# The sparse mixing stage of a two-layer GNN and MoE kernel: three places in the order of its step

## The chip, the cores and the metric

One Trainium2 chip, one of its cores. The metric is the device time of the kernel in microseconds; lower is better.

## The reference

Two layers, each a graph network and a mixture of experts, with a residual around each: x is 3125 rows of 256 floats, with 50000 edges. The part that matters here is the second expert mix of layer 0 and the start of the second graph network:

```python
    moe = jnp.sum(topk_w[..., None] * sel, axis=2)   # two expert rows a token
    y = x + moe
    ... (y - mu) / jnp.sqrt(var + EPS) * gamma + beta
  x = x + that
  feat = _layernorm(x, axis=-1)
  h_self = feat @ W_self
  h_neigh = feat @ W_neigh
  h_sparse = _maxk(h_neigh, 32)        # the 32 largest of each row, the rest 0
  summed = segment_sum(h_sparse[src], dst)
  neigh = summed / max(deg, 1)
  x = x + h_self + neigh
```

## The kernel before, in words

The rows lie in 25 tiles of 128 rows. The kernel runs in stages with a barrier between them: sums over edges and the node network, routing, experts, then the stage of the change (`sparse_products`, from 781 to 957 us), then the second sums over edges, routing and experts. All is in 32-bit floats.

In `sparse_products` each engine runs its own list of steps (`tile_steps`, called by every engine with the lag of its last part). In step k a part with lag n works on tile k - n; all 25 tiles and the steps behind them are written out, since `peeled` is `IT`. Nothing but these lists and the semaphores sets the order. What a tile goes through:

- lag 0: ScalarE writes the tile's two gather indices and weights (`Mix.indices`, L2066 and L2067), GpSimd gathers two expert rows for each token (`Mix.gather`, L2072), SP loads the token's own row (`Mix.load_own`, L2078)
- lag 1: ScalarE scales the two (`Mix.scale`, L2085), GpSimd adds them and the own row in two sums (`Mix.add`, L2092 and L2094)
- lag 2: VectorE takes the statistics of that row and joins them (`myst`, `mymv`), ScalarE its deviation (`myrs`, L707), VectorE inverts it, centres and scales the row (L2258) and updates X (L2265, two tiles in SBUF), then takes the statistics of X
- lag 3: ScalarE's deviation of X (`mxrs`, L707), its inverse, and ScalarE's normalized row (L2172)
- lag 4: TensorE turns it (L604), ScalarE copies the turned row (`m0nT`, L2168), TensorE makes the dense product with both weights (`m0ps_d`, L2202) and adds X (L2203), ScalarE copies the neighbour half to `m0HD` (L2180) and the other half to X (L2181)
- lag 5: VectorE finds the largest 32 of the row in four rounds of MAX8 (L2226) and match-replace (L2233), which leaves struck places in `m0WK`
- lag 6: ScalarE makes a mask of them (L2164), GpSimd multiplies it with the row (L2132), SP stores the sparse row (L677), TensorE multiplies it with the dense part of the adjacency matrix, summed over all tiles (`m0ps_sum`, L2208)

Each engine takes its parts of a step in the order in which `step` has them, and waits at one before it goes on to the next. In VectorE's list the four rounds of lag 5 alternate with the parts of lags 2 and 3; it starts with MAX8 on `m0HD`. Buffers hold five tiles (`TU`).

Of the kernel before, what the change touches and what calls it, by code (L numbers as in the profile page):

```python
# [12 lines left out]
ALU = mybir.AluOpType  # L13
# [23 lines left out]
def build(nc, a, out):  # L37
# [5 lines left out]
    IT = T // TU  # L43
# [157 lines left out]
    with ExitStack() as ctx:  # L201
        def sb(name, shape, dt=F32, c=ctx):
            return c.enter_context(nc.sbuf_tensor(name, shape, dt))
# [6 lines left out]
        def sem(name):  # L210

            step_sems.append(nc.alloc_semaphore(name=name))
            return step_sems[-1]
# [380 lines left out]
        def tile_of(t3, t):  # L594

            return t3[:, ds(t, 1), :].rearrange("p a d -> p (a d)")

        def rows_of(dram, t):
            return dram[ds(t * P, P), :]
# [7 lines left out]
        def tile_steps(eng, step, most, peeled=1):  # L607

            def turn(i, u):
                def at(lag, with_round=False):
                    t = i * TU + u - lag
                    if isinstance(t, int) and not 0 <= t < T:
                        return None
                    return (t, (u - lag) % TU, i + (u - lag) // TU) if with_round else (t, (u - lag) % TU)
                step(at)

            for i in range(peeled):
                for u in range(TU):  # L620
                    turn(i, u)
            if peeled < IT:
                with eng.Fori(peeled, IT) as i:
                    for u in range(TU):
                        turn(i, u)
            for u in range(most):
                turn(IT, u)
# [21 lines left out]
        def wait_tile(eng, semaphore, t, ago=0, per=1):  # L649

            n = ((t.n if isinstance(t, Turn) else t) + 1 - ago) * per
            if not (isinstance(n, int) and n <= 0):
                eng.wait_ge(semaphore, n)
# [1443 lines left out]
        def sparse_products():  # L2097
            STRUCK = -2.0 ** 127
            with ExitStack() as c:
                H, N3 = (NR[:, k * TU:(k + 1) * TU, :] for k in range(2))  # L2100
                nT = sb("m0nT", [P, TU, K2, P], F32, c)
                HD = sb("m0HD", [P, TU, D], F32, c)
                WK = sb("m0WK", [P, TU, D], F32, c)
# [7 lines left out]
                y_norm, x_norm = Norm("my", c, eps5[:]), Norm("mx", c, eps5[:])  # L2111
                mixer = Mix("m0", c, NB0)
                S = {n: sem("M0" + n) for n in ("centred", "x_ready", "mean_ready", "n_ready", "turned", "nT_ready", "dense",
                                                "dense_in", "max8", "replaced", "masked", "sparse", "w_in", "summed", "one_set")}
# [3 lines left out]
                @block.gpsimd  # L2118
                def _(pool):
                    nc.gpsimd.memset(minus_one[:], -1.0).then_inc(S["one_set"], 1)  # L2120

                    def step(at):
                        if x := at(0):
                            mixer.gather(pool, *x)
                        if x := at(1, True):
                            t, s, r = x
                            wait_tile(pool, S["x_ready"], t, TU)
                            mixer.add(pool, nc.gpsimd, t, s, r, H[:, s, :])
                        if x := at(6):
                            t, s = x  # L2130
                            wait_tile(pool, S["masked"], t)
                            nc.gpsimd.tensor_tensor(WK[:, s, :], WK[:, s, :], HD[:, s, :], ALU.mult).then_inc(S["sparse"], 1)  # L2132

                    tile_steps(pool, step, 6, peeled=IT)

                @block.sync
                def _(sp):
                    def step(at):
                        if x := at(0):
                            mixer.load_own(sp, *x)  # L2140
                        if x := at(6):
                            t, s = x
                            wait_tile(sp, S["sparse"], t)
                            hs_stores.store(sp, rows_of(hs_dram, t), WK[:, s, :], s)

                    for k, name in enumerate(("L1_gnn_W_self", "L1_gnn_W_neigh")):
                        sp.dma_start(w_dense[:, :, k * D:(k + 1) * D], a[name].rearrange("(k p) n -> p k n", p=P)).then_inc(S["w_in"], 16)
                    hs_stores.begin(sp)
                    tile_steps(sp, step, 6, peeled=IT)
                    hs_stores.wait_all(sp)  # L2150

                @block.scalar
                def _(act):
                    def step(at):
                        if x := at(3):
                            x_norm.deviation(act, *x)
                        if x := at(0):
                            mixer.indices(act, *x)
                        if x := at(1, True):
                            mixer.scale(act, *x)  # L2160
                        if x := at(6):
                            t, s = x
                            act.wait_ge(S["replaced"], t * 4 + 4)
                            nc.scalar.activation(WK[:, s, :], WK[:, s, :], ACT.Relu, bias=minus_one[:], scale=-2.0 ** -126).then_inc(S["masked"], 1)  # L2164
                        if x := at(4):
                            t, s = x
                            wait_tile(act, S["turned"], t)
                            nc.scalar.activation(nT[:, s, :, :].rearrange("p k n -> p (k n)"), ps_n[:, 0:D], ACT.Copy).then_inc(S["nT_ready"], 1)  # L2168
                        if x := at(3):
                            t, s = x  # L2170
                            wait_tile(act, S["mean_ready"], t)
                            nc.scalar.activation(N3[:, s, :], tile_of(X, t), ACT.Identity, bias=mr[:, s:s + 1],  # L2172
                                                 scale=x_norm.inverse(s)).then_inc(S["n_ready"], 1)
                        if x := at(2):
                            y_norm.deviation(act, *x)
                        if x := at(4):
                            t, s = x
                            wait_tile(act, S["dense"], t)
                            wait_tile(act, S["sparse"], t, TU)
                            nc.scalar.activation(HD[:, s, :], ps_d[:, D:2 * D], ACT.Copy)  # L2180
                            nc.scalar.activation(tile_of(X, t), ps_d[:, 0:D], ACT.Copy).then_inc(S["dense_in"], 1)  # L2181

                    act.wait_ge(S["one_set"], 1)
                    tile_steps(act, step, 6, peeled=IT)
                    act.wait_ge(S["summed"], T)
                    for h in range(K2):
                        nc.scalar.activation(sumT[:, h, 0:DW], ps_sum[h][:, 0:DW], ACT.Copy)

                @block.tensor
                def _(pe):  # L2190
                    pe.wait_ge(S["w_in"], 32)

                    def step(at):
                        if x := at(4):
                            t, s = x
                            wait_tile(pe, S["n_ready"], t)
                            wait_tile(pe, S["nT_ready"], t, 1)
                            turn2(ps_n, N3[:, s, :], S["turned"])
                            wait_tile(pe, S["nT_ready"], t)
                            wait_tile(pe, S["dense_in"], t, 1)  # L2200
                            for k in range(K2):
                                nc.tensor.matmul(ps_d[:], nT[:, s, k, :], w_dense[:, k, :], start=(k == 0), stop=False)  # L2202
                            nc.tensor.matmul(ps_d[:, 0:D], ident[:], tile_of(X, t), start=False, stop=True).then_inc(S["dense"], 1)  # L2203
                        if x := at(6):
                            t, s = x
                            wait_tile(pe, S["sparse"], t)
                            for h in range(K2):
                                last = nc.tensor.matmul(ps_sum[h][:, 0:DW], WK[:, s, h * P:(h + 1) * P], tile_of(adj, t)[:, 0:DW],  # L2208
                                                        start=isinstance(t, int) and t == 0, stop=isinstance(t, int) and t == T - 1)
                            last.then_inc(S["summed"], 1)  # L2210

                    tile_steps(pe, step, 6, peeled=IT)

                @block.vector
                def _(dve):
# [233 lines left out]
```

## Time and profile before

| what | value |
|---|---|
| median of 3 runs | 1451.84 us |
| lowest and highest | 1451.36 and 1455.35 us |
| profiled execution, its own time | 1452.28 us |
| its span | 1450.4 us |
| TensorE busy over the span | 78% |
| VectorE, GpSimd, ScalarE | 55%, 52%, 29% |
| mean granted clock of TensorE | 0.878 |

Busy shares are averages over stages that are limited by different things; the stage of the change is an eighth of the span. The clock is the share of full speed that was granted: 1.00 is 2.4 GHz, 0.50 is 1.2 GHz. A timeline row has start and duration in microseconds, the engine, the line, and in brackets how long its engine had been idle before it and what ended that.

### The profile page before, as it was taken

What the parts mean: (1) busy time and instruction counts of PE and PEld (TensorE: products, weight loads), DVE (VectorE), ACT (ScalarE), POOL (GpSimd) and SP (SyncE); (2) the same over time, 40 slices, a digit from 0 to 9 for tenths busy, and PEclk for the clock granted to TensorE, in tenths of its full rate; (3) what the DMA queues carried; (4) which work ended last, traced back from release to release, by engine and by line L of the source; (5) the groups of instructions that cost most, each with busy time, mean ns of one, the idle gap of its engine ahead of it and who ended that gap; (6) DMA issues with size and microseconds to landing.
All of it is one profiled execution on the core that took longest, in us unless ns stands there. A gap on an engine that the chain in (4) does not pass through costs nothing. (4 is left out here: it accounts for less than half of the span.)

```text
span 1450.4 us, 27138 instructions
## 1 busy us (share of the span) xinstructions
PE 1125.4 (78%) x7229; PEld 962.6 (66%) x7230; DVE 797.2 (55%) x2652; ACT 418.2 (29%) x1306; POOL 761.0 (52%) x844
## 2 busy tenths in 40 slices
PE   1588998898997469999994777748888897488880
PEld 0488888887887259999994333337767786377670
DVE  7467788888555632111113799937776334733335
ACT  3201122221123134444443555540000011344330
POOL 6677777777500032222223677547667772077770
PEclk9989999999998579999997799965599895699995
DMA  5655555555400059999995232143333432333337
GB/s 180 174 143 140 142 142 151 139 145 137 113 12 12 14 184 347 350 352 351 352 339 167 62 91 89 57 154 108 104 98 110 116 114 77 122 123 95 97 98 270
DMA packets 186769, 220.01 MB, mean 152 GB/s; under 512 B 69103, under 2 KB 148503, under 8 KB 186382
## 3 DMA queue, kind: packets, MB, share of 16 engines
q1 hardware_dynamic: 148240, 125.81, 27.0%
q0 software_dynamic: 32352, 87.30, 20.6%
q10 hardware_dynamic: 6046, 5.40, 1.2%
q8 instruction: 53, 0.87, 0.2%
q14 instruction: 78, 0.64, 0.2%
HBM read 187.33 MB, written 32.19 MB: 151 GB/s over the span
## 5 line engine op out<-in xcount | busy, mean ns | idle before, releaser
L774 POOL DMA_INDIRECT O0G<-n_rows,src_tab x260 | 266.5, 1025 | 90.0 <-issue 88.2
L774 POOL DMA_INDIRECT O1G<-sparse_rows,src_tab x188 | 179.8, 956 | 77.4 <-issue 62.8
L1891 POOL DMA_INDIRECT e0xs<-token_rows,e0idx x64 | 60.5, 946 | 194.8 <-ACT e0idx L1978 192.8
L793 PE MATMUL O0ps_sums<-O0OH,O0G 128*128 128x80 f32 x1040 | 139.6, 292 | 17.0 <-DMA O0G<-n_rows,src_tab 14.3
L2032 DVE TENSOR_TENSOR e0ys<-e0ps_y,NR 128x256 f32<-128x256 f32 x64 | 27.2, 425 | 221.4 <-PE e0ps_y L1950 221.4
L793 PEld LDWEIGHTS O0ps_sums<-O0OH,O0G 128*128 128x128 f32 x1040 | 132.5, 206 | 22.3 <-issue 15.9
L793 PEld LDWEIGHTS O1ps_sums<-O1OH,O1G 128*128 128x128 f32 x752 | 118.0, 244 | 17.6 <-issue 15.3
L1936 PE MATMUL e0ps_h<-e0xT,e0W 128*128 128x128 f32 x1024 | 127.5, 279 | 2.2 <-DMA e0W<-in_L_ffn_w 2.2
L793 PE MATMUL O1ps_sums<-O1OH,O1G 128*128 128x80 f32 x752 | 118.8, 327 | 12.8 <-DMA O1G<-sparse_rows,src_tab 6.5
L1936 PEld LDWEIGHTS e0ps_h<-e0xT,e0W 128*128 128x128 f32 x1024 | 122.1, 195 | 2.4 <-DMA e0W<-in_L_ffn_w 2.4
L1950 PE MATMUL e0ps_y<-e0W,e0hidT 128*128 128x256 f32 x512 | 121.3, 380 | 0.0
L1992 ACT ACTIVATE e0hidT<-e0ps_h,b_cols 128x128 f32<-128x128 f32 x256 | 73.0, 368 | 94.6 <-PE e0ps_h L1936 94.6
L1950 PEld LDWEIGHTS e0ps_y<-e0W,e0hidT 128*128 128x128 f32 x512 | 92.9, 191 | 10.0
L1899 POOL DMA_INDIRECT e1xs<-token_rows,token x56 | 54.5, 972 | 49.6 <-POOLq L223 32.8
L2072 POOL DMA_INDIRECT m0Y<-expert_out,m0gidx x50 | 52.9, 1058 | 37.9 <-ACT m0gidx L2066 27.8
L2202 PE MATMUL m0ps_d<-m0w_dense,m0nT 128*128 128x512 f32 x100 | 55.0, 676 | 19.0 <-ACT m0nT L2168 19.0
L1447 PE MATMUL O0ps<-O0hT,w_mlp 128*128 128x128 f32 x400 | 61.2, 302 | 10.3 <-ACT O0hT L1422 10.3
L881 DVE TENSOR_TENSOR adj<-adj,O0ps_adj 128x200 f32 x132 | 47.9, 363 | 36.7 <-issue 15.8
L2296 ACT ACTIVATE O1nT<-O1ps_n 128x256 f32<-128x256 f32 x25 | 9.6, 383 | 202.0 <-PE O1ps_n L604 202.0
L1904 POOL DMA_INDIRECT placed_rows<-e1ys,dest x56 | 58.0, 1036 | 17.9 <-issue 13.1
L1408 ACT ACTIVATE O0yT<-O0ps,b_mlp 128x128 f32<-128x128 f32 x100 | 31.1, 362 | 122.2 <-PE O0ps L1447 122.0
L1447 PEld LDWEIGHTS O0ps<-O0hT,w_mlp 128*128 128x128 f32 x400 | 55.0, 212 | 11.9 <-ACT O0hT L1422 11.6
(372 smaller groups left out, 2423.8 us busy)
## 6 DMA issues: line engine op xcount, KB each, us to landing
e0W<-in_L_ffn_w SPq DMA_DIRECT2D x128, 512.0 KB, 5.8
O0EA<-in_edge_attr SPq DMA_DIRECT2D x97, 128.0 KB, 3.0
expert_out<-e0ys SPq DMA_DIRECT2D x64, 128.0 KB, 5.2
O0G<-n_rows,src_tab POOLq DMA_INDIRECT x260
e1W_all<-in_L_ffn_w SPq DMA_DIRECT2D x16, 256.0 KB, 6.1
n_rows<-NR SPq DMA_DIRECT2D x5, 640.0 KB
token_rows<-O0N SPq DMA_DIRECT2D x25, 128.0 KB, 2.9
m0own<-token_rows SPq DMA_DIRECT2D x25, 128.0 KB, 2.1
```

The lines of the kernel that those rows point to most:

```text
L774: pool.indirect_dma_start(out=self.G[:, s, k, :], out_offset=None, in_=self.rows_dram, in_offset=bass.IndirectOffsetOnAxis(ap=src_tab[:, g ...
L793: last = nc.tensor.matmul(self.ps[o % 2][0:rows.shape[1], half * P:half * P + WINDOW], rows, self.OH[:, h, k, 0:WINDOW], start=(k == 0), s ...
L881: nc.vector.tensor_tensor(window, window, self.ps[:, j * 256:j * 256 + AW].rearrange("p (t w) -> p t w", t=T), ALU.add).then_inc(self.adde ...
L1447: last = nc.tensor.matmul(ps_l[:, m * P:(m + 1) * P], w_mlp[:, l, k, m * P:(m + 1) * P], hT[:, s, k, :], start=(k == 0), stop=(k == K2 - 1))
L1891: pool.indirect_dma_start(out=xs[:, s, :], out_offset=None, in_=token_dram, in_offset=bass.IndirectOffsetOnAxis(ap=idx[:, s:s + 1], axis=0 ...
L1899: pool.indirect_dma_start(out=xs[:, b % BU, :], out_offset=None, in_=token_dram, in_offset=bass.IndirectOffsetOnAxis(ap=token[:, b:b + 1], ...
L1904: pool.indirect_dma_start(out=placed_dram, out_offset=bass.IndirectOffsetOnAxis(ap=dest[:, b:b + 1], axis=0), in_=ys[:, b % BU, :], in_off ...
L1936: last = nc.tensor.matmul(ps_h[:, s % 2, j * P:(j + 1) * P], W1[:, s, k, j * P:(j + 1) * P], xT[:, s, k, :], start=(k == 0), stop=(k == K2 ...
L1950: last = nc.tensor.matmul(ps_y[:, s % 2, 0:D], hidT[:, s, j, :], rows, start=(j == 0), stop=(j == FJ - 1))
L1992: last = nc.scalar.activation(hidT[:, s, j, :], ps_h[:, s % 2, j * P:(j + 1) * P], func, bias=b1_cols[:, ds(e * FJ + j, 1)])
L2072: pool.indirect_dma_start(out=self.Y[:, s, k, :], out_offset=None, in_=ys_dram, in_offset=bass.IndirectOffsetOnAxis(ap=self.idx[:, s, k:k ...
L2202: nc.tensor.matmul(ps_d[:], nT[:, s, k, :], w_dense[:, k, :], start=(k == 0), stop=False)
```

## The change

Three edits in the lists of `sparse_products`, with no instruction added or taken away:

1. TensorE's adjacency product moves from lag 6 to lag 7, and so does SP's store of the sparse row; both lists get one step more at the end.
2. On GpSimd the sparse row (lag 6) stands between the gathers (lag 0) and the two sums (lag 1), no longer behind the sums.
3. On ScalarE the row deviation (`y_norm.deviation`, lag 2) stands ahead of the copy of the turned row (lag 4) and the normalized row (lag 3), no longer behind them.

```diff
--- before.py
+++ after.py
@@ -2122,14 +2122,14 @@
                     def step(at):
                         if x := at(0):
                             mixer.gather(pool, *x)
+                        if x := at(6):
+                            t, s = x
+                            wait_tile(pool, S["masked"], t)
+                            nc.gpsimd.tensor_tensor(WK[:, s, :], WK[:, s, :], HD[:, s, :], ALU.mult).then_inc(S["sparse"], 1)
                         if x := at(1, True):
                             t, s, r = x
                             wait_tile(pool, S["x_ready"], t, TU)
                             mixer.add(pool, nc.gpsimd, t, s, r, H[:, s, :])
-                        if x := at(6):
-                            t, s = x
-                            wait_tile(pool, S["masked"], t)
-                            nc.gpsimd.tensor_tensor(WK[:, s, :], WK[:, s, :], HD[:, s, :], ALU.mult).then_inc(S["sparse"], 1)
 
                     tile_steps(pool, step, 6, peeled=IT)
 
@@ -2138,7 +2138,7 @@
                     def step(at):
                         if x := at(0):
                             mixer.load_own(sp, *x)
-                        if x := at(6):
+                        if x := at(7):
                             t, s = x
                             wait_tile(sp, S["sparse"], t)
                             hs_stores.store(sp, rows_of(hs_dram, t), WK[:, s, :], s)
@@ -2146,7 +2146,7 @@
                     for k, name in enumerate(("L1_gnn_W_self", "L1_gnn_W_neigh")):
                         sp.dma_start(w_dense[:, :, k * D:(k + 1) * D], a[name].rearrange("(k p) n -> p k n", p=P)).then_inc(S["w_in"], 16)
                     hs_stores.begin(sp)
-                    tile_steps(sp, step, 6, peeled=IT)
+                    tile_steps(sp, step, 7, peeled=IT)
                     hs_stores.wait_all(sp)
 
                 @block.scalar
@@ -2162,6 +2162,8 @@
                             t, s = x
                             act.wait_ge(S["replaced"], t * 4 + 4)
                             nc.scalar.activation(WK[:, s, :], WK[:, s, :], ACT.Relu, bias=minus_one[:], scale=-2.0 ** -126).then_inc(S["masked"], 1)
+                        if x := at(2):
+                            y_norm.deviation(act, *x)
                         if x := at(4):
                             t, s = x
                             wait_tile(act, S["turned"], t)
@@ -2171,8 +2173,6 @@
                             wait_tile(act, S["mean_ready"], t)
                             nc.scalar.activation(N3[:, s, :], tile_of(X, t), ACT.Identity, bias=mr[:, s:s + 1],
                                                  scale=x_norm.inverse(s)).then_inc(S["n_ready"], 1)
-                        if x := at(2):
-                            y_norm.deviation(act, *x)
                         if x := at(4):
                             t, s = x
                             wait_tile(act, S["dense"], t)
@@ -2201,7 +2201,7 @@
                             for k in range(K2):
                                 nc.tensor.matmul(ps_d[:], nT[:, s, k, :], w_dense[:, k, :], start=(k == 0), stop=False)
                             nc.tensor.matmul(ps_d[:, 0:D], ident[:], tile_of(X, t), start=False, stop=True).then_inc(S["dense"], 1)
-                        if x := at(6):
+                        if x := at(7):
                             t, s = x
                             wait_tile(pe, S["sparse"], t)
                             for h in range(K2):
@@ -2209,7 +2209,7 @@
                                                         start=isinstance(t, int) and t == 0, stop=isinstance(t, int) and t == T - 1)
                             last.then_inc(S["summed"], 1)
 
-                    tile_steps(pe, step, 6, peeled=IT)
+                    tile_steps(pe, step, 7, peeled=IT)
 
                 @block.vector
                 def _(dve):
```

On ScalarE, one step in the middle of the stage before the change; `myrs` is the row deviation, `m0nT` the turned row:

```order
L707 ACTIVATE mxrs<-mxmv,eps 128x1
L2066 ACTIVATE m0gidx<-slot 128x2
L2067 ACTIVATE m0w<-top_w 128x2
L2085 ACTIVATE m0Y<-m0Y,m0w 128x256 x2
L2164 ACTIVATE m0WK<-m0WK,m0minus_one 128x256
L2168 ACTIVATE m0nT<-m0ps_n 128x256
L2172 ACTIVATE NR<-X,m0mr,mxrs 128x256
L707 ACTIVATE myrs<-mymv,eps 128x1
L2180 ACTIVATE m0HD<-m0ps_d 128x256
L2181 ACTIVATE X<-m0ps_d 128x256
```

The same step of the changed kernel:

```order
L2164 ACTIVATE m0WK<-m0WK,m0minus_one 128x256
L707 ACTIVATE myrs<-mymv,eps 128x1
L2170 ACTIVATE m0nT<-m0ps_n 128x256
L2174 ACTIVATE NR<-X,m0mr,mxrs 128x256
L2180 ACTIVATE m0HD<-m0ps_d 128x256
L2181 ACTIVATE X<-m0ps_d 128x256
```

The row deviation has moved ahead of the copy of the turned row.

On GpSimd, two steps in the middle of the stage before the change; L2072 are the gathers, L2092 and L2094 the sums, L2132 the sparse row:

```order
L2072 DMA m0Y<-expert_out,m0gidx 128x256 x2
L2092 TENSOR_TENSOR NR<-m0Y,m0own 128x256
L2094 TENSOR_TENSOR NR<-m0Y,NR 128x256
L2132 TENSOR_TENSOR m0WK<-m0WK,m0HD 128x256
L2072 DMA m0Y<-expert_out,m0gidx 128x256 x2
L2092 TENSOR_TENSOR NR<-m0Y,m0own 128x256
```

And of the changed kernel, where the sparse row has the line L2128:

```order
L2072 DMA m0Y<-expert_out,m0gidx 128x256 x2
L2128 TENSOR_TENSOR m0WK<-m0WK,m0HD 128x256
L2092 TENSOR_TENSOR NR<-m0Y,m0own 128x256
L2094 TENSOR_TENSOR NR<-m0Y,NR 128x256
L2072 DMA m0Y<-expert_out,m0gidx 128x256 x2
L2128 TENSOR_TENSOR m0WK<-m0WK,m0HD 128x256
```

The first of the three products behind the gathers is now the sparse row. On TensorE the order within a step is the same, transposes, dense product, adjacency product; the last belongs to a tile one earlier, as the diff shows.

## Rows read from the trace of the kernel before

**Rows 1.** Waits from 780 to 960 us: who waited for whom, total us, times, longest.

```profile
PE m0ps_sum L2208 <- POOL m0WK L2132: 27.5, 20, 3.0
...
DVE myrs L711 <- ACT myrs L707: 1.7, 3, 0.6
```

**Rows 2.** Timeline of one step, 872 to 879 us: start, duration, engine, instruction.

```profile
872.23 0.29 ACT L707 ACTIVATE mxrs<-mxmv,eps 128x1 f32<-128x1 f32 x1 [0.34 <-DVE mxmv L703]
...
872.43 0.19 ACT L2066 ACTIVATE m0gidx<-slot 128x2 int32<-128x2 int32 x1
...
872.66 0.42 DVE L2226 MAX8 m0v<-m0HD 128x8 f32<-128x256 f32 x1
...
874.17 0.17 DVE L703 BATCH_NORM_AGGREGATE mymv<-myst 128x2 f32<-128x6 f32 x1
874.19 0.38 ACT L2168 ACTIVATE m0nT<-m0ps_n 128x256 f32<-128x256 f32 x1 [0.28 <-PE m0ps_n L604]
...
874.63 1.98 PE L2202 MATMUL m0ps_d<-m0w_dense,m0nT 128*128 128x512 f32 x4 [0.47 <-ACT m0nT L2168]
...
875.98 0.74 POOL L2092 TENSOR_TENSOR NR<-m0Y,m0own 128x256 f32<-128x256 f32 x1
...
876.08 0.94 DVE L2265 SCALAR_TENSOR_TENSOR X<-NR,myrs,X 128x256 f32<-128x256 f32 x1
...
877.36 0.38 ACT L2181 ACTIVATE X<-m0ps_d 128x256 f32<-128x256 f32 x1
...
878.62 0.42 DVE L2226 MAX8 m0v<-m0HD 128x8 f32<-128x256 f32 x1
```

**Rows 3.** Timeline, the step from 825.80: first sum and update of X.

```profile
828.68 0.73 POOL L2092 TENSOR_TENSOR NR<-m0Y,m0own 128x256 f32<-128x256 f32 x1
...
829.21 0.49 DVE L2265 SCALAR_TENSOR_TENSOR X<-NR,myrs,X 128x256 f32<-128x256 f32 x1
```

**Rows 4.** Timeline, VectorE: first and last of 18 step starts.

```profile
825.80 0.42 DVE L2226 MAX8 m0v<-m0HD 128x8 f32<-128x256 f32 x1
...
926.22 0.42 DVE L2226 MAX8 m0v<-m0HD 128x8 f32<-128x256 f32 x1
```

**Rows 5.** Timeline, two steps at the beginning of the stage.

```profile
805.49 0.43 DVE L2226 MAX8 m0v<-m0HD 128x8 f32<-128x256 f32 x1 [3.34 <-ACT X L2181]
...
806.29 0.37 ACT L2168 ACTIVATE m0nT<-m0ps_n 128x256 f32<-128x256 f32 x1
...
806.72 3.78 PE L2202 MATMUL m0ps_d<-m0w_dense,m0nT 128*128 128x512 f32 x4 [1.75 <-ACT m0nT L2168]
...
811.67 0.38 ACT L2181 ACTIVATE X<-m0ps_d 128x256 f32<-128x256 f32 x1
...
812.30 0.43 DVE L2226 MAX8 m0v<-m0HD 128x8 f32<-128x256 f32 x1 [0.76 <-ACT X L2181]
...
813.50 0.37 ACT L2168 ACTIVATE m0nT<-m0ps_n 128x256 f32<-128x256 f32 x1
```

**Rows 6.** A stretch: its length, busy time of PE, PEld, DVE, ACT, POOL, PEclk, DMA share, GB/s.

```profile
818.00:840.00 22.00, 15.90 (x46) 7.96 (x45) 19.12 (x75) 13.56 (x44) 14.57 (x17) 0.97 0.30 86
```

**Rows 7.** Timeline, TensorE in the stage's last steps: dense product and the next transposes.

```profile
932.83 1.98 PE L2202 MATMUL m0ps_d<-m0w_dense,m0nT 128*128 128x512 f32 x4 [0.73 <-ACT m0nT L2168]
...
936.37 0.38 PE L604 MATMUL m0ps_n<-ident,NR 128*128 128x128 f32 x2
```

**Rows 8.** Stretches outside the stage: idle TensorE, and what follows it.

```profile
70.50:72.40 1.90, 0.00 (x0) 0.00 (x0) 1.47 (x5) 0.00 (x0) 1.52 (x2) 1.00 0.87 196
72.50:76.00 3.50, 3.50 (x35) 3.36 (x35) 2.52 (x8) 0.00 (x0) 2.76 (x3) 1.00 0.57 154
537.00:539.00 2.00, 0.00 (x0) 0.00 (x0) 0.00 (x0) 1.31 (x6) 1.41 (x2) 1.00 1.04 384
539.60:542.90 3.30, 3.30 (x16) 3.21 (x15) 0.00 (x0) 0.38 (x2) 0.78 (x1) 0.50 1.07 365
543.00:546.00 3.00, 3.00 (x23) 2.80 (x22) 1.40 (x4) 1.13 (x5) 0.01 (x1) 1.00 1.03 344
```

## The prediction

> **What bounds the kernel now.** I read first the waits of the mixing stage (about 780 to 958 us), then one of its steps in the timeline, then the starts of all steps, then the stage's beginning and TensorE's clock elsewhere. The list of waits makes the adjacency product look like the trouble: it waits 27.5 us for GpSimd's sparse rows, and VectorE waits 1.7 us for the row deviation [rows 1]. Both figures are idle time of engines; whether they cost anything is seen in the step.
>
> A step begins where VectorE takes the largest eight of a new tile (MAX8 on m0HD): at 872.66, and next at 878.62, 5.96 us later [rows 2]. VectorE has only gaps of some tenths in between, so the step is as long as VectorE's work in it. One piece of that is not work: the update of X starts at 876.08 and takes 0.94 us. It starts 0.10 us after GpSimd's first sum (875.98) [rows 2]. In the step from 825.80 the sum had started 0.53 us ahead of the update, and that took 0.49 us [rows 3]. So a GpSimd instruction on two SBUF tiles that has just begun holds VectorE's two-tile update back by 0.45 us, and without it a step would be 5.51 us. From 825.80 to 926.22 there are 17 steps in 100.42 us, 5.91 us each [rows 4]: nearly all are of the kind with the collision.
>
> What starts GpSimd's instruction then? ScalarE writes the gather's indices at 872.43, right behind the deviation that waited for VectorE [rows 2]; two gathers follow, and then the first sum. GpSimd follows VectorE at a fixed distance, which is why the collision comes back each step.
>
> **The change part by part.**
>
> *Adjacency product one step later (lag 7).* TensorE no longer stands between GpSimd and the transposes. The 27.5 us [rows 1] go, but in this step ScalarE's copy m0nT, which waited 0.28 us for the transposes, leads to X at 877.36, over a microsecond ahead of the MAX8 that needs it [rows 2]. That hides the gain: worth 0 in the steady steps. The lag-7 store on SP and the one extra step at the end hold only work that is ready or waits for the last sparse row as before: 0. The weight loads and four matmuls per tile are the same in number.
>
> *Sparse row between gathers and sums.* GpSimd runs the same instructions. The sparse product takes the place where the first sum stood; it too reads two 128x256 tiles, and its mask is ready early. So the collision stays, with another partner: 0, bounded by 0.45 us per step each way. The sums end one instruction later, 0.74 us by the length of such a row [rows 2]. Their reader is VectorE's row statistics in the next step, and GpSimd's three products from 875.98 on end near 878.2, before that step begins at 878.62: 0; were this cover gone, the statistics would wait by at most the 0.74.
>
> *Row deviation first.* VectorE's join of the row statistics starts 1.51 us into the step and takes 0.17 [rows 2]. ScalarE now stops at the deviation until then, and only afterwards copies the transposes. A deviation and what follows it start 0.20 us apart (872.23, 872.43), so the copy m0nT starts at 1.70 + 0.20 = 1.90 us into the step instead of 1.53. From there it is a closed loop: 0.44 to the dense product, 2.73 to the copy of X, 0.38 for that copy [rows 2], 0.25 from its end to the next MAX8 (811.67 + 0.38 to 812.30) [rows 5]: 5.70 us. That is 0.26 under the 5.96, so it is hidden at full clock; without the collision it would be the bound, at 5.70 instead of 5.51. Some steps of the 17 escape the collision now (100.42 against 17 x 5.96 = 101.32, 0.90 less); they would gain less. I put +0.4, between 0 and +0.9; and +0.4 for the last two steps with a deviation, which have no gathers (0.2 each).
>
> *The beginning.* Here TensorE is at 1.2 GHz: the mean clock from 818 to 840 is 0.97 [rows 6], so 0.03 x 22 x 2 = 1.3 us of it are still slow, until 819.3. The steps at 805.49 and 812.30 are 6.81 us apart, and VectorE waits for X; the path from dense product to X takes 4.95 us there (806.72 to 811.67) against 2.73. m0nT starts 0.80 and 1.20 us into these steps [rows 5]. It will be 1.90: +1.1 and +0.7, 1.8 together. If the clock rises when it did, the dense product of the second step, begun at 815.7 (1.8 after 813.9), has run 3.6 of its 4.95 us by then; the other 1.35 take 1.35 x 2.73 / 4.95 = 0.75, which gives back 0.6: **+1.2**. If the clock rises a step earlier, 0; if a step later, 1.8 + 2.22 - 0.26 = 3.8.
>
> *TensorE's gap.* This is the cost I think decides. Today its idle time in a step lies in two pieces: 0.47 us before the dense product [rows 2], and the wait for GpSimd before the adjacency product, 27.5 us in 20 waits, 1.4 each [rows 1]. With the product free of its wait, dense, adjacency and transposes run in one piece. The tail shows that piece: from 932.83 to 936.37 + 0.38, 3.92 us [rows 7]. In a step it runs from 1.90 + 0.44 = 2.34 to 6.26, and the next dense product starts at 5.96 + 2.34 = 8.30: **one gap of 2.04 us** in each step. That is longer than either piece now. Elsewhere there are six gaps of 1.9 to 2.2 us at 2.4 GHz, the first at 70.50 and the last at 537.00. After four the clock stayed, as from 72.50; after two it fell to 1.2 GHz, as from 539.60 to 542.90, and was back at 543.00 [rows 8]. So I take a fall in one of three steps, 5.7 of 17. A fall lasts 3.3 us at least, in which half the work is lost: 1.65 at most, less the 0.26 of slack, 1.4; where a part of it covers the adjacency product, for which nobody waits, less. Between 0 and 1.4 I take 1.2, as the low stretch begins near the dense product: 5.7 x 1.2 = **+6.8**.
>
> The sum: 1.2 + 6.8 + 0.4 + 0.4 = +8.8. The profiled execution took 1452.28 us (span 1450.4), 0.44 over the median of 1451.84; 1452.28 + 8.8 - 0.44 = **1460.6 us**. A measurement of this kernel can tell 0.3%, 4.4 us, from no change.
>
> **The rivals.**
>
> *No falls, collision stays.* The gap is harmless, as four of six were. Left are 1.2 + 0.8: 1453.8 us, no change. For it: TensorE works without a stop for the 3.9 us around each gap. Against it: two of six.
>
> *The collision goes.* The sum starts only 0.10 us ahead of the update. If the sparse product starts that little later, VectorE goes first. From the point where the two change places, a step is 5.70 us by ScalarE's loop, 17 x 5.70 = 96.9 against 100.4, and TensorE's gap shrinks to 1.78 us, with fewer falls: 1451.84 + 1.2 + 0.4 - 3.5 = 1449.9, no change. Against it: gathers and indices keep their places, and at the beginning, where VectorE waited for X, the order was the same.
>
> *The same, with the shorter step.* If ScalarE's loop is shorter than I work out, a step can reach 5.51: 93.7 against 100.4, so 1451.84 + 1.2 - 6.7 = 1446.3 us, **faster**. It needs m0nT 0.2 us earlier than the join allows, so I give it little.
>
> *A fall in every step.* 17 x 1.2 = 20.4 in place of 6.8: 1474.2. Against it: a slow step fills the following gap.
>
> The Trainium skill, TensorE: Matmul & The Clock Gate, section "A second HAM failure mode: psum-queue depth-cycling", says that frequent short idles between groups of matmuls can send the clock down and up again and again; that is this rival, and the trace agrees only in part, since four of its six such gaps passed without a fall. The section "HAM oscillation — how this bites in real kernels" has it for waits of 3 to 5 us (its figure), longer than the gap here; by that the first rival would hold, yet the fall at 539.60 came after less.
>
> **How the numbers follow.** Chances: falls in some steps 0.50, in every step 0.05, no falls with the collision 0.22, collision gone at 5.70 a step 0.13, the shorter step 0.10. Slower is 0.55, within 0.3% 0.22 + 0.13 = 0.35, faster 0.10. The likeliest case alone runs from three falls and an early clock at the start (3.6 + 0.8: 1456, against the median) to one fall in every second step (8.5 x 1.4 = 11.9, with 2.0 more: 1466). The range takes in the two cases of no change, 1450 to 1466, and leaves out the shorter step and the fall in every step.
>
> **What would show it.** Right: MAX8 to MAX8 still 5.96 us in most steps, the update of X still 0.94 us, now right behind the sparse product; m0nT 1.9 us into the step; one TensorE gap of about 2 us in place of two; stretches with a clock of 0.5 between 830 and 930, and steps of 7 us and more there; the wait of the adjacency product for GpSimd gone. Wrong: the clock at 1.0 throughout, or an update of 0.49 us with steps of 5.7 us or less. Another stage that differs by over 2 us would be outside all of it.

## The result, and the profile after

| | before | after |
|---|---|---|
| median of 10 runs each | 1452.12 us | 1468.07 us |
| lowest and highest | 1447.17 and 1459.18 us | 1459.19 and 1471.55 us |
| profiled execution, its own time | 1452.28 us | 1472.53 us |
| its span | 1450.4 us | 1470.6 us |
| mean granted clock of TensorE | 0.878 | 0.874 |

The changed kernel is slower: ratio 1.0099, with a 95% interval of 1.0075 to 1.0123, or 14.4 us; the medians lie 15.95 us apart. That is clear of the noise, and under 2%. The sign was predicted; the time, 1468.07 us, lies above the range of 1450 to 1466.

Where the time lies in the two profiled executions (step starts: MAX8 on `m0HD`, [rows 4] and [rows 5] of before, and the rows below):

| stretch of the stage | before | after | more | predicted |
|---|---|---|---|---|
| first MAX8 to the fourth | 20.31 | 21.44 | 1.13 | 1.2 |
| the 17 steps from there | 100.42 | 112.16 | 11.74 | 6.8 + 0.4 |
| from there to the last MAX8 | 20.43 | 22.46 | 2.03 | 0.4 |
| these together | 141.16 | 156.06 | 14.90 | 8.8 |

From the first index write to the first MAX8 it is 24.70 us against 24.54. The rest of the execution differs by 1.9 us ahead of these and 3.3 us behind them. The changed code is not the cause of the 3.3: from the last MAX8 to the first gather of the next stage (L774) it is 13.63 us in after and 13.64 in before. From the last MAX8 to the end of the span it is 503.7 us in before, 507.0 in after, and 504.6 to 509.4 in the profiled executions of the ten kernels below; the profiled execution of after is itself 4.5 us over its median. By the prediction's last sign, another stage that differs by over 2 us, the 3.3 us lie outside it.

Timeline of after, VectorE, starts of the first, the fourth, the 21st and the last tile: start, duration, engine, instruction, and in brackets the idle time before and what ended it.

```profile
807.53 0.43 DVE L2226 MAX8 m0v<-m0HD 128x8 f32<-128x256 f32 x1 [4.27 <-ACT X L2181]
...
828.97 0.43 DVE L2226 MAX8 m0v<-m0HD 128x8 f32<-128x256 f32 x1 [1.55 <-ACT X L2181]
...
941.13 0.42 DVE L2226 MAX8 m0v<-m0HD 128x8 f32<-128x256 f32 x1
...
963.59 0.42 DVE L2226 MAX8 m0v<-m0HD 128x8 f32<-128x256 f32 x1
```

Now two neighbouring steps, from 867.35 and from 873.32, in the timeline of after. They answer to [rows 2].

```profile
867.35 0.43 DVE L2226 MAX8 m0v<-m0HD 128x8 f32<-128x256 f32 x1 [1.93 <-ACT X L2181]
867.41 0.38 PE L604 MATMUL m0ps_n<-ident,NR 128*128 128x128 f32 x2
...
869.27 0.36 ACT L2170 ACTIVATE m0nT<-m0ps_n 128x256 f32<-128x256 f32 x1
...
869.68 1.98 PE L2202 MATMUL m0ps_d<-m0w_dense,m0nT 128*128 128x512 f32 x4 [1.89 <-ACT m0nT L2170]
...
870.68 0.73 POOL L2128 TENSOR_TENSOR m0WK<-m0WK,m0HD 128x256 f32<-128x256 f32 x1
870.77 0.94 DVE L2265 SCALAR_TENSOR_TENSOR X<-NR,myrs,X 128x256 f32<-128x256 f32 x1
...
871.94 1.45 PE L2208 MATMUL m0ps_sum<-adj,m0WK 128*128 128x384 f32 x4
...
872.42 0.38 ACT L2181 ACTIVATE X<-m0ps_d 128x256 f32<-128x256 f32 x1
...
873.23 0.38 PE L604 MATMUL m0ps_n<-ident,NR 128*128 128x128 f32 x2
...
873.32 0.42 DVE L2226 MAX8 m0v<-m0HD 128x8 f32<-128x256 f32 x1
...
875.73 3.64 PE L2202 MATMUL m0ps_d<-m0w_dense,m0nT 128*128 128x512 f32 x4 [2.12 <-ACT m0nT L2170]
...
880.16 0.38 ACT L2181 ACTIVATE X<-m0ps_d 128x256 f32<-128x256 f32 x1
...
880.91 0.43 DVE L2226 MAX8 m0v<-m0HD 128x8 f32<-128x256 f32 x1 [1.44 <-ACT X L2181]
```

The first step is as predicted: 5.97 us long, the update of X at 0.94 us, begun 0.09 us after the sparse product, which has taken the first sum's place; `m0nT` 1.92 us in; dense product, adjacency product and transposes in one piece, and behind them one gap: 2.12 us here, 2.04 or 2.05 in seven of the 17 steps, and 1.89 or 1.90 in six of those that follow a fall. In the second step the dense product takes 3.64 us, not 1.98; the copy of X starts 6.84 us into the step, not 5.07, and VectorE waits 1.44 us for it. The step is 7.59 us long.

Windows of after over these and the steps around them: length, busy time of PE, PEld, DVE, ACT and POOL, PEclk, DMA share, GB/s.

```profile
841.80:862.30 20.50, 13.00 (x42) 6.91 (x41) 18.93 (x74) 12.24 (x41) 14.61 (x16) 1.00 0.26 78
862.30:865.70 3.40, 3.40 (x5) 1.34 (x6) 2.87 (x11) 0.31 (x1) 3.28 (x4) 0.50 0.36 116
865.70:875.90 10.20, 6.19 (x22) 3.50 (x21) 7.96 (x32) 6.39 (x22) 6.09 (x8) 1.00 0.23 67
875.90:879.30 3.40, 3.40 (x5) 1.32 (x6) 3.16 (x11) 0.27 (x1) 3.16 (x4) 0.50 0.42 121
879.30:889.60 10.30, 6.37 (x22) 3.58 (x21) 8.27 (x33) 6.61 (x22) 6.16 (x7) 1.00 0.22 65
889.60:893.00 3.40, 3.40 (x6) 1.46 (x5) 3.09 (x11) 0.04 (x1) 2.92 (x4) 0.50 0.45 139
```

The clock falls to 1.2 GHz (0.50) for 3.4 us at 838.4, 862.3, 875.9, 889.6, 903.2, 916.9 and 930.5, seven times in the 17 steps, and once more at 944.2, in the last steps. From 862.3 on it is every second step. The stretch at 838.4 begins 1.1 us behind the start of a dense product, the other seven 0.1 to 0.7 us behind it (875.73 and 875.9 above).

The list of waits of before, from 780 to 960 us, where TensorE waits for `m0nT`: who waited for whom, total, times, longest. It stands beside the first line of [rows 1].

```profile
PE m0ps_d L2202 <- ACT m0nT L2168: 19.0, 25, 3.0
```

The list of waits of after, from 780 to 985 us:

```profile
PE m0ps_d L2202 <- ACT m0nT L2170: 49.8, 25, 3.0
...
DVE m0v L2226 <- ACT X L2181: 18.6, 12, 4.3
...
PE m0ps_sum L2208 <- POOL m0WK L2128: 3.0, 1, 3.0
```

The wait that the change was to remove is gone, 27.5 us down to 3.0. TensorE waits for `m0nT` in one piece instead (19.0 us before, 49.8 now), and VectorE, the bound, now waits for the copy of X.

### The profile page after: what moved, and what is told of

Read it like the earlier page. It is cut to its first block and busy times, and to the rows that moved or that the text cites. A ratio compares the mean times of both kernels' runs of the same rounds, so it can differ in the third digit from the quotient of the medians.

```text
span 1470.6 us, 27138 instructions
## 1 busy us (share of the span) xinstructions
PE 1128.8 (77%) x7229; PEld 963.9 (66%) x7230; DVE 799.1 (54%) x2652; ACT 416.8 (28%) x1306; POOL 768.0 (52%) x844
## 5 line engine op out<-in xcount | busy, mean ns | idle before, releaser
L774 POOL DMA_INDIRECT O0G<-n_rows,src_tab x260 | 271.1, 1043 | 90.0 <-issue 87.5
L774 POOL DMA_INDIRECT O1G<-sparse_rows,src_tab x188 | 179.9, 957 | 79.5 <-issue 62.7
L2202 PE MATMUL m0ps_d<-m0w_dense,m0nT 128*128 128x512 f32 x100 | 65.6, 791 | 49.8 <-ACT m0nT L2170 49.8
L2072 POOL DMA_INDIRECT m0Y<-expert_out,m0gidx x50 | 53.6, 1072 | 48.7 <-ACT m0gidx L2066 38.8
L2202 PEld LDWEIGHTS m0ps_d<-m0w_dense,m0nT 128*128 128x128 f32 x100 | 20.1, 222 | 72.6 <-ACT m0nT L2170 56.4
```

The source lines that it names most:

```text
L774: pool.indirect_dma_start(out=self.G[:, s, k, :], out_offset=None, in_=self.rows_dram, in_offset=bass.IndirectOffsetOnAxis(ap=src_tab[:, g ...
L2072: pool.indirect_dma_start(out=self.Y[:, s, k, :], out_offset=None, in_=ys_dram, in_offset=bass.IndirectOffsetOnAxis(ap=self.idx[:, s, k:k ...
```

## The experiments

The theory: edit 1 pushes TensorE's idle time together into one gap in each step; the clock falls behind some of these gaps; edit 3 starts the copy `m0nT` later and so takes away the slack that would hide most of a fall; the falls make the loss. The rivals: the loss is ScalarE's later copy alone, or GpSimd's new order and the collision alone, each at full clock. The gap is that of a step that no fall disturbs. "Falls" below are counted in each kernel's own profiled execution, in the 17 steps from the fourth MAX8 on; times are medians of 5 to 12 runs beside runs of the kernel before on the same chip.

| kernel | edits | gap ahead of the dense product | m0nT into the step | falls | the 17 steps | ratio, 95% interval |
|---|---|---|---|---|---|---|
| before | none | 0.47 us | 1.53 us | 0 | 100.42 us | |
| E1 | 1 | 2.04 | 1.15 | 5 | 103.58 | 1.0015 [0.9993, 1.0037] |
| E2 | 3 | 0.84 | 1.92 | 0 | 101.28 | 1.0012 [0.9994, 1.0029] |
| E3 | 2 | 1.63 | 1.15 | 0 | 101.18 | 0.9996 [0.9974, 1.0018] |
| E9 | 1, 2 | 2.04 | 1.15 | 5 | 103.04 | 1.0021 [1.0006, 1.0037] |
| E5 | 1, 3 | 2.04 | 1.92 | 5 | 107.60 | 1.0093 [1.0068, 1.0117] |
| after | 1, 2, 3 | 2.04 | 1.92 | 7 | 112.16 | 1.0099 [1.0075, 1.0123] |
| E4 | 1, 2, 3, gap filled | 0.74 | 1.92 | 0 | 101.63 | 1.0011 [0.9988, 1.0033] |

Each count is of one execution, and some of these lie off their kernel's median: E3's and E5's 5.9 us under it, E9's 6.1 and after's 4.5 us over it. The mean granted clock over all runs of each kernel bears the counts out. It is 0.869 in after, 0.872 in E5, 0.873 in E1 and 0.874 in E9, the four with the gap of 2.04 us; it is 0.880 in E2, 0.881 in E3 and 0.882 in E4, and 0.879 to 0.880 in the runs of the kernel before beside them.

**E1, the product one step later alone.**

```diff
-                        if x := at(6):
+                        if x := at(7):
                             t, s = x
                             wait_tile(pe, S["sparse"], t)
```

(The same on SP, and one step more at the end of both lists.)

> Only the first edit: adjacency product and store at lag 7; GpSimd's and ScalarE's orders as before. Theory (the clock falls in the gap): dense, adjacency product and transposes still run in one piece of 3.9 us, so the gap of 2.0 us a step and the clock stretches of 0.5 between 830 and 930 us are there without the other two edits. As ScalarE copies the turned row some 0.7 us earlier, a fall costs less than the 1.5 us of the changed kernel, about 0.8: 1455 to 1461 us. Rival (the row deviation that ScalarE waits for is the price): about 1452 us, clock 1.0 throughout.

Measured: 1455.81 us. The timeline of E1, one gap, TensorE and VectorE:

```profile
836.47 0.38 PE L604 MATMUL m0ps_n<-ident,NR 128*128 128x128 f32 x2
838.89 3.44 PE L2202 MATMUL m0ps_d<-m0w_dense,m0nT 128*128 128x512 f32 x4 [2.04 <-ACT m0nT L2168]
...
844.06 0.43 DVE L2226 MAX8 m0v<-m0HD 128x8 f32<-128x256 f32 x1 [0.69 <-ACT X L2181]
```

The gap and the falls are there with edit 1 alone, yet this fall makes VectorE wait only 0.69 us, and the step from 837.33 is 6.73 us long; the five such steps are 5.99 to 6.73 us long. `m0nT` starts 0.77 us earlier than in after, so a large part of each fall is hidden.

**E2, the row deviation first alone.**

```diff
+                        if x := at(2):
+                            y_norm.deviation(act, *x)
                         if x := at(4):
...
-                        if x := at(2):
-                            y_norm.deviation(act, *x)
```

> Only the third edit: row deviation ahead of the copy of the turned row. Theory: the adjacency product still waits for GpSimd, so TensorE's idle time stays in two pieces of under 1 us, the clock stays at 1.0 from 830 to 930 us and the steps at 5.96 us; only the slow beginning and the tail cost: about 1454 us. Rival (the deviation is the price): 1464 us or more, with steps well over 5.96 us at full clock.

Measured: 1455.69 us; the clock is at 1.00 from 817.6 to 933.4, with one fall behind that, in the last steps. The product still waits for GpSimd and cuts TensorE's idle time in two, 0.84 and 0.93 us. A copy at 1.92 us, at full clock, is nearly free: the first rival falls.

**E3, the sparse row between gathers and sums alone.**

```diff
+                        if x := at(6):
+                            t, s = x
+                            wait_tile(pool, S["masked"], t)
...
                         if x := at(1, True):
```

> Only the second edit: sparse row between gathers and sums, product still at lag 6. Theory: the sparse row is ready about 4.1 us into the step, when the dense product ends, so the product follows it without a gap, all idle time of TensorE is again one piece of 2.0 us and the clock falls as in the run of the first edit alone: 1455 to 1461 us. Rivals (only the lag matters, or only the deviation): about 1452 us, clock 1.0.

Measured: 1453.20 us, and my expectation of falls missed. Windows of E3 from the rise at the start to the end of the steps, then one step of TensorE:

```profile
812.40:945.40 133.00, 93.33 (x270) 45.38 (x269) 120.57 (x458) 70.77 (x223) 85.93 (x97) 1.00 0.25 75
```

```profile
833.23 0.59 PE L2203 MATMUL m0ps_d<-X,ident 128*128 128x256 f32 x2
833.97 1.56 PE L2208 MATMUL m0ps_sum<-adj,m0WK 128*128 128x384 f32 x4
835.36 0.38 PE L604 MATMUL m0ps_n<-ident,NR 128*128 128x128 f32 x2
837.38 1.98 PE L2202 MATMUL m0ps_d<-m0w_dense,m0nT 128*128 128x512 f32 x4 [1.63 <-ACT m0nT L2168]
```

The product still has to wait a little for the sparse row (its start is 0.74 us behind that of the addition of X; 0.43 in after), and so the gap is 1.63 us, not 2.04. With 1.63 us in nearly every step, and 2.31 us once, the clock never fell in this execution.

**E9 (edits 1 and 2) and E5 (edits 1 and 3)**: after, with the deviation put back, and with the sparse row put back.

```diff
-                        if x := at(2):
-                            y_norm.deviation(act, *x)
                         if x := at(4):
...
+                        if x := at(2):
+                            y_norm.deviation(act, *x)
```

> The changed kernel without its third edit: product at lag 7, sparse row first, row deviation in its old place. Theory: the falls come as with the first edit alone (5 to 8 between 830 and 930 us), but as the turned row is copied 0.8 us earlier each costs about 0.7 us in place of 1.5: 1453 to 1458 us. Rival (the loss is in GpSimd's order together with the lag): 1464 us or more.

```diff
-                        if x := at(6):
-                            t, s = x
-                            wait_tile(pool, S["masked"], t)
...
                         if x := at(1, True):
```

> The changed kernel without its second edit: product at lag 7 and deviation first, GpSimd's sums ahead of the sparse row as before. Theory: one gap of 2.0 us a step and ScalarE's slack of 0.26 us are as in the changed kernel, and GpSimd's order matters to neither: a fall in about every second step at 1.5 us each, 1464 to 1470 us. Rival (all three edits are needed for the loss): about 1456 us, as with one edit alone.

Measured: E9 1456.36 us, E5 1466.49 us. Edit 2 is not needed for the loss: edits 1 and 3 together make it, and neither makes it alone. Edits 2 and 3 together were not run. The ratios of the three edits alone add up to 0.23%, and E5 stands at 0.93%.

**E4, all three edits and the gap filled.** Behind the transposes TensorE makes two more products of the identity and the weights for each tile, into a bank of their own (`ps_fill`, allocated beside the others) that nothing reads.

```diff
                             turn2(ps_n, N3[:, s, :], S["turned"])
+                            for _ in range(2):
+                                nc.tensor.matmul(ps_fill[:, 0:DW], ident[:], w_dense[:, 0, 0:DW], start=True, stop=True)
```

> The changed kernel with two more products of 128x384 behind the transposes of each tile, into a bank of PSUM that nobody reads: TensorE works 1.3 us more a step, inside the gap. Theory: the clock stays at 1.0 from 835 to 950 us, steps are 5.96 us, and the time goes back to 1452 to 1456 us although more work is done. Rival (the deviation or GpSimd's later sums are the price): 1468 us as in the changed kernel, or more.

Measured: 1453.28 us. Windows of E4, the whole of the steps, and its timeline, one step of TensorE:

```profile
820.00:951.00 131.00, 113.78 (x352) 60.50 (x350) 117.90 (x445) 68.63 (x217) 83.28 (x96) 1.00 0.25 74
```

```profile
869.73 0.38 PE L604 MATMUL m0ps_n<-ident,NR 128*128 128x128 f32 x2
869.95 1.46 PE L2201 MATMUL m0ps_fill<-m0w_dense,ident 128*128 128x384 f32 x4
872.17 1.98 PE L2205 MATMUL m0ps_d<-m0w_dense,m0nT 128*128 128x512 f32 x4 [0.77 <-ACT m0nT L2171]
```

TensorE does 1.5 us more work in each step, and the loss is gone: the lists of the other engines are those of after, the collision and the copy at 1.92 us are there, only the gap is not. This shows that the gap, by way of the clock, makes the loss. The rival on GpSimd's order falls as well. The clock is also up from 804.4 on, so that the first three steps take 18.20 us (21.44 in after, 20.31 in before); from the first MAX8 to the last it is 141.42 us, against 156.06 and 141.16. It is no win over before.

**Can the collision be had away?** The prediction put the collision at 0.45 us a step, so four kernels tried to move GpSimd out of the update's way. E8 is edit 1 with ScalarE's index write behind the scaling, so that the gathers start later; E10 is the same with edit 3 as well.

```diff
-                        if x := at(0):
-                            mixer.indices(act, *x)
                         if x := at(1, True):
                             mixer.scale(act, *x)
+                        if x := at(0):
+                            mixer.indices(act, *x)
```

> Only the first edit, and ScalarE writes the gather indices behind the scaling of the two rows in place of ahead of it, so GpSimd's gathers and sums come about 0.8 us later in the step. Theory (the collision of GpSimd's first sum with VectorE's update of X is 0.45 us of each step, and a shorter step leaves a shorter gap): the update of X takes 0.47 to 0.49 us, steps are 5.5 us, TensorE's gap 1.6 us, the clock stays at 1.0, and the time is about 1446 us, under both kernels. Rival (something else is right behind, such as GpSimd or TensorE): steps of 5.9 us and 1452 us or more.

> As the run with the late index, but with the row deviation first as in the change. Theory: without the collision the step is set by ScalarE's loop, 5.70 us by the sum of its parts, and TensorE's gap is about 1.8 us: fewer falls than in the changed kernel, each costing up to 1.6 us as there is no slack, 1450 to 1460 us. Rival (the loop is shorter than worked out): steps of 5.5 us and about 1446 us.

Measured: E8 1465.11 us, ratio 1.0094 [1.0066, 1.0122]; E10 1478.38 us, 1.0174 [1.0146, 1.0201]. Both expectations fell. The timeline of E8, first at the beginning of the stage, then two updates of X with GpSimd's instructions ahead of them:

```profile
787.78 1.00 POOL L2072 DMA_INDIRECT m0Y<-expert_out,m0gidx  x1 [5.35 <-ACT m0gidx L2066]
```

```profile
838.83 1.00 POOL L2072 DMA_INDIRECT m0Y<-expert_out,m0gidx  x1 [0.30 <-issue]
839.15 1.04 DVE L2265 SCALAR_TENSOR_TENSOR X<-NR,myrs,X 128x256 f32<-128x256 f32 x1
839.85 0.92 POOL L2092 TENSOR_TENSOR NR<-m0Y,m0own 128x256 f32<-128x256 f32 x1
...
865.57 1.01 POOL L2072 DMA_INDIRECT m0Y<-expert_out,m0gidx  x1 [0.30 <-issue]
865.78 0.47 DVE L2265 SCALAR_TENSOR_TENSOR X<-NR,myrs,X 128x256 f32<-128x256 f32 x1
```

The sum comes late enough, but the second gather, with the sum right behind it, now lies over the update, and the update still takes 1.04 us; where that gather had begun only 0.21 us ahead, it took 0.47. Besides, the second tile's gathers now wait for the first tile's scaling, 5.35 us: from the first index write to the first MAX8 it is 31.92 us, 7.4 more than before, and from there to the last MAX8 146.80, 5.6 more (seven falls). Together 13.0 us, about the measured loss (the medians lie 12.7 us apart). In E10 these are 8.1 and 11.4 (six falls), 19.5 of the 22.6 us by which the span of its profiled execution is longer; the rest of these lies in other stages. The medians lie 26.0 us apart, and what makes the remainder stays open.

E6 goes the other way: the kernel before, with ScalarE's index and weight writes ahead of the deviation of X. E11 also writes the weights ahead of the indices. The expectation of E6 was written behind that of E11, and "the same" in it means E11.

```diff
-                        if x := at(3):
-                            x_norm.deviation(act, *x)
                         if x := at(0):
                             mixer.indices(act, *x)
+                        if x := at(3):
+                            x_norm.deviation(act, *x)
```

> The same with the indices ahead of the weights, so the gathers start 0.1 us earlier still. Theory: near an edge; where the step has been 5.96 us long the second sum starts at 3.39 us, 0.02 us ahead of the update, and holds it, where it has been 5.5 us long it does not: either 1446 or 1452 us. Rival: no difference from the run with the weights first.

```diff
-                nc.scalar.activation(self.idx[:, s, :], tile_of(slot, t), ACT.Copy).then_inc(self.idx_ready, 1)
                 nc.scalar.activation(self.w[:, s, :], tile_of(top_w, t), ACT.Copy).then_inc(self.w_ready, 1)
+                nc.scalar.activation(self.idx[:, s, :], tile_of(slot, t), ACT.Copy).then_inc(self.idx_ready, 1)
```

> The kernel before, with ScalarE writing gather weights and then indices at the head of its step, ahead of the deviation of X that waits for VectorE. In the runs with the late index VectorE's update of X was held by GpSimd's second gather in place of its first sum; it went through at once only between two GpSimd instructions. Theory: with the index some 0.3 us earlier the first sum has let go of SBUF when the update starts (3.41 us into the step) and the second sum has not begun: the update takes 0.47 to 0.56 us, steps are 5.5 to 5.6 us, idle time of TensorE stays in two pieces, the clock stays at 1.0, about 1446.5 us. Rival (the order finds its old distance again, or the second sum takes the place of the first): steps of 5.96 us and 1452 us.

Measured: E6 1454.20 us, ratio 1.0001 [0.9985, 1.0017]; E11 1455.28 us, 1.0011 [0.9991, 1.0031]. No gain that a measurement can tell: the 1446.5 us of E11's theory did not come. The timeline of E11, one step:

```profile
895.51 0.73 POOL L2092 TENSOR_TENSOR NR<-m0Y,m0own 128x256 f32<-128x256 f32 x1
895.60 0.94 DVE L2258 SCALAR_TENSOR_TENSOR NR<-NR,mymv,ln_rows 128x256 f32<-128x256 f32 x1
...
897.09 0.73 POOL L2132 TENSOR_TENSOR m0WK<-m0WK,m0HD 128x256 f32<-128x256 f32 x1
897.53 0.57 DVE L2265 SCALAR_TENSOR_TENSOR X<-NR,myrs,X 128x256 f32<-128x256 f32 x1
```

GpSimd, freed from VectorE, runs ahead until its first sum meets VectorE's centring instead. In E6 stretches of 5.70 us a step take turns with steps of 5.9 to 6.1; its 17 steps take 99.04 us, 1.4 less than before, too little to be seen in the medians. So the collision moves, and nothing here removed it. No version beat the kernel before.

## Why the prediction was right in its direction and wrong in its size

**The step that failed is the term of TensorE's gap: "a fall in one of three steps, 5.7 of 17", at 1.2 us each, +6.8.** Measured: seven in the 17 steps and one more in the last steps, at 1.5 us each. E4 has the same lists without falls, and its 17 steps take 101.63 us; so the seven cost 112.16 - 101.63 = 10.5 us, 1.5 each, and with the eighth it is 12.0. Both factors were too low for the changed kernel.

The price: I put 1.4 us as the most and took 1.2, on the thought that a part of the low stretch covers the adjacency product. In most falls it doesn't, since the stretch begins just behind the dense product's start and covers nearly all of the path to X. In the step from 873.32 the copy of X comes 1.77 us later than in the one ahead of it, 0.08 of that because `m0nT` is itself later, so 1.69 us is the fall's; in a step without a fall the copy ends 0.52 us ahead of the next MAX8 (872.42 + 0.38 to 873.32), after a fall MAX8 starts 0.37 us behind it (880.16 + 0.38 to 880.91). So 0.15 us is hidden, not 0.26, and 1.54 is left.

The price is not a constant, as it goes by where the stretch begins. Where that is up to 0.5 us behind the start of the dense product, the step is 1.54 to 1.63 us over 5.96 in after and E5; at 0.7 us it is 1.40 to 1.45, at 1.1 us 1.03 (838.4 in after), and at 1.25 us 0.88 (863.7 in E5). The five of E5 come to 1.28 us on average, near the 1.2 of the prediction; the changed kernel had more of the early ones.

The count: it was drawn from six single gaps elsewhere, of which two had led to a fall [rows 8]. Those are single gaps, tens of microseconds and more apart; here the same gap comes back every 6 us. In the 17 steps of after nine gaps were of 1.98 us or more, and a fall followed seven of them; in after, E1, E5 and E9 together it followed 21 of 40 such gaps, and one of the 28 shorter ones (1.90 us, E5). What holds the count under one in each step is, as far as the rows show, what the rival of a fall in every step was marked down for: a slow step ends TensorE's work late and shortens the next gap, to 1.89 us behind the fall at 862.3, after which none follows. Which of the long gaps bring a fall stays open, and so does why five came in E5 and seven in after, with the same gap and the same copy; each is the count of one execution, E5's 5.9 us under its median and after's 4.5 us over it. The upper end of the likeliest case had one fall in every second step; with 1.54 us in place of 1.4 and one in the last steps it would have held the time.

**The other terms.** The start was given as +1.2 and took +1.13, but not by the way that I described: I let the clock rise where it did before, at 819.3.

Windows of after at the start, columns as above:

```profile
807.64:811.06 3.42, 1.20 (x3) 0.68 (x4) 3.07 (x14) 1.84 (x5) 2.31 (x3) 1.00 0.12 38
811.06:814.47 3.41, 2.72 (x6) 1.14 (x4) 2.61 (x9) 1.08 (x6) 1.33 (x2) 0.50 0.12 38
814.47:817.88 3.41, 1.23 (x3) 0.68 (x4) 3.06 (x14) 2.19 (x6) 2.37 (x3) 1.00 0.14 38
817.88:828.12 10.24, 7.38 (x13) 3.63 (x12) 8.06 (x29) 3.33 (x12) 6.53 (x8) 0.50 0.29 90
```

It rose and fell twice, and was up again at 828.1, until the first fall in the steps. Two early rises and a late end cancel, so that number is right by luck. The term for the short steps, +0.4 with an end of +0.9, is +1.2 by E4's 17 steps against 100.42: besides ScalarE's loop, which makes 5.49 to 5.51 us into 5.7 to 5.8, edit 2 lengthens one step from 5.50 to 6.16 us (E3) by a longer collision, an update of 1.12 us where sparse product and sum follow each other; the prediction had bounded this edit by 0.45 us a step, and this step lost 0.66. The last steps without a fall are about +0.5, as given.

**What held.** The wait of the adjacency product was worth nothing. The steady step of VectorE, the update of X held by the sparse product, `m0nT` at 1.92 us (1.90 given) and the gap of 2.04 us came out to a few hundredths. The rivals of a collision that goes didn't occur; "no falls, collision stays", at 1453.8, is what E4 shows once the gap is filled (1453.28), in part by luck, since its first three steps took 18.20 us and not the 21.5 of that rival.

The Trainium skill, TensorE: Matmul & The Clock Gate, section "HAM oscillation — how this bites in real kernels", describes the trouble for waits of 3 to 5 us; the trace disagrees in size, as the falls of after came behind gaps of 2.04 to 2.40 us. Its section "A second HAM failure mode: psum-queue depth-cycling", by which frequent short idles send the clock down and up, is the one that the trace bears out, with eight falls here; but frequent gaps of 1.63 us (E3) gave none.

## What to carry to other kernels

Before a wait off the critical path is removed, look at what its place does for the rest: here the wait split TensorE's idle time in two, and joining the pieces cost the clock. Cost such a fall at its full worth, the delay of the path that it covers less the slack that is left, and count it by how often the gap comes back, not by single gaps elsewhere. And a slack that is free at full clock (`m0nT` 0.77 us later: 0.1% in E2) is the cover against a slow stretch: with it a step with a fall was at most 0.8 us over the 5.96 (E1 and E9), without it up to 1.6.

## What the runs showed of the hardware

Gaps of 1.63 us in nearly every step, with a single one of 2.31 us among them, left the clock at 1.00 for 133 us (E3); in the four kernels where gaps of 2.04 us came back it fell in five to seven of 17 steps, for 3.4 us each time. A steady gap between the two was not tried.

VectorE's instruction on two SBUF tiles is held by GpSimd's products (0.94 us against 0.47 where one began 0.09 us ahead). In E8 and E10 the update of X was also held, at 0.69 to 1.07 us, where a gather had begun 0.29 to 0.66 us ahead of it and a sum came right behind the gather; I had not expected that. It was not held where the gather had begun 0.21 us ahead or less. Nor was the centring (L2258, also two tiles) held by the first gather, behind which comes the second; the timeline of E8:

```profile
831.43 1.03 POOL L2072 DMA_INDIRECT m0Y<-expert_out,m0gidx  x1 [1.34 <-ACT m0gidx L2066]
831.90 0.47 DVE L2258 SCALAR_TENSOR_TENSOR NR<-NR,mymv,ln_rows 128x256 f32<-128x256 f32 x1
```

In E6, where a sum came behind a gather begun 0.60 us ahead, the centring was held as well (0.76 us at 832.15). So whether the gather holds VectorE's instruction or the sum that waits behind it is not shown. The Trainium skill, SBUF — State Buffer, section "SBUF: two separate sides", says that VectorE and GpSimd share a pair of ports, and that whoever starts first keeps it for the whole instruction; for a VectorE instruction with two inputs in SBUF this is said of GpSimd instructions that read SBUF, and the gather reads its indices there. The trace agrees that the update is held where a product began 0.09 us ahead of it (0.94 us against 0.47), and in E8 at 839.15; it disagrees at 865.78 and 831.90, where the gather had started first and VectorE's instruction was not held.
